# Group 0's probabilities in buffers of their own, and group 1's scores inside group 2's projections

## The edit

Group 0 gets `probs_first` and `bias_first`. TensorE computes both scores of group 1 between the second and the last third of group 2's projections, ahead of group 0's transposes, which from now on wait until group 1's scores were taken out of `ps_att`. VectorE's and ScalarE's lists of slots 1 and 2 are reordered to match: group 1's bias add, maximum and first exponentials stand among group 0's normalisation, copies and contexts. GpSimd's list is as it was. The core of the diff:

```diff
+        probs_first = sb("probs_first", [P, PAIR, HEADS * P])
+        bias_first = sb("bias_first", [P, PAIR, P])
...
+        def probs_of(g):
+            return probs_first if g == 0 else probs
+        def bias_of(g):
+            return bias_first if g == 0 else bias
...
 SyncE
             def load_adjacency(g):
-                if live(g - 1):
+                if g > 1:
                     sp.wait_ge(scores_biased[PAIR - 1], through(g - 1))
...
+            load_adjacency(1)
             move_heads(1)
-            load_adjacency(1)
             move_heads(2)
...
 TensorE
             def transpose_probs(g, b):
                 pe.wait_ge(probs_ready[b], through(g, 2))
+                if g == 0:
+                    pe.wait_ge(scores_biased[b], through(1))
...
 TensorE, first_scores (slot 1)
-                project_qk(2, range(3))
+                project_qk(2, range(2))
+                for b in range(PAIR):
+                    scores(1, b)
+                project_qk(2, range(2, 3))
                 for b in range(PAIR):
                     transpose_probs(0, b)
...
 TensorE, slot_program
                     for b in range(PAIR):
-                        if t == 2:
-                            scores(g_scores, b)
                         output_product(g_attn, b)
...
                     for b in range(PAIR):
                         project_v(t, b)
+                        if t == 2:
+                            transpose_probs(g_scores, b)
                 if t == 2:
-                    transpose_probs(g_scores, 0)
                     transpose_x1(g_attn)
                     context(g_scores, 0)
-                    transpose_probs(g_scores, 1)
                     scores(t, 0)
                     context(g_scores, 1)
...
 ScalarE, first_scores
                 queries_keys_hi(2, 1)
+                up_weight_hi(2)
+                exponentials(1, 0, 0)
+                queries_keys_hi(2, 2)
                 for b in range(PAIR):
                     probsT_out(0, b)
-                queries_keys_hi(2, 2)
-                for b in range(PAIR):
-                    context_hi(0, b)
-                up_weight_hi(2)
+                context_hi(0, 0)
+                exponentials(1, 0, 1)
+                context_hi(0, 1)
...
 ScalarE, slot_program
                     if t == 2:
+                        exponentials(g_scores, 1, half)
                         attention_squares(g_attn, half)
...
                 if t == 2:
-                    probsT_out(g_scores, 0)
+                    for b in range(PAIR):
+                        probsT_out(g_scores, b)
...
 VectorE, first_scores (bias_and_max is now bias_scores and maxima)
                 bias_and_max(0, 1)
-                for b in range(PAIR):
-                    for half in range(2):
-                        normalise(0, b, half)
+                for half in range(2):
+                    normalise(0, 0, half)
+                normalise(0, 1, 0)
+                bias_and_max(1, 0)
+                normalise(0, 1, 1)
+                bias_scores(1, 1)
                 queries_keys_lo(2, 1)
+                maxima(1, 1)
+                queries_keys_lo(2, 2)
+                context_lo(0, 0)
                 queries_keys_hi(2, 0)
                 queries_keys_lo(2, 0)
-                queries_keys_lo(2, 2)
-                for b in range(PAIR):
-                    context_lo(0, b)
+                context_lo(0, 1)
...
 VectorE, slot_program
                     if t == 2:
+                        normalise(g_scores, 0, b)
                         residual1(g_attn, b)
...
                 if t == 2:
-                    for b in range(PAIR):
-                        norm1(g_attn, b)
+                    norm1(g_attn, 0)
...
                     normalise(g_scores, 1, 1)
+                    norm1(g_attn, 1)
                     transposed_x1_lo(g_attn)
```

More of the change, by code:

```diff
@@ L253, in by_dma @@
             return g - 1
+        def probs_of(g):
+            return probs_first if g == 0 else probs
+        def bias_of(g):
+            return bias_first if g == 0 else bias
         def by_head(g, b):
             order = "p (h j r) -> p h j r" if blocks_by_pe(g) else "p (j h r) -> p h j r"
-            return probs[:, b].rearrange(order, h=HEADS, r=TILE)
+            return probs_of(g)[:, b].rearrange(order, h=HEADS, r=TILE)
         def heads_of(g):
@@ L308, in load_adjacency @@
             def load_adjacency(g):
-                if live(g - 1):
+                if g > 1:
                     sp.wait_ge(scores_biased[PAIR - 1], through(g - 1))
-                sp.dma_start(bias[:], group_rows(adj, g)).then_inc(bias_loaded, 16)
+                sp.dma_start(bias_of(g)[:], group_rows(adj, g)).then_inc(bias_loaded, 16)
             def load_residual(g):
@@ L561, in transpose_probs @@
                 pe.wait_ge(probs_ready[b], through(g, 2))
+                if g == 0:
+                    pe.wait_ge(scores_biased[b], through(1))
                 for head in range(HEADS):
-                    mm = pe.transpose(ps_att[b][:, head * P:(head + 1) * P], probs[:, b, head * P:(head + 1) * P], ident[:])
+                    mm = pe.transpose(ps_att[b][:, head * P:(head + 1) * P],
+                                      probs_of(g)[:, b, head * P:(head + 1) * P], ident[:])
                 mm.then_inc(probsT_done[b], 1)
@@ L603, in scores @@
             def scores(g, b):
-                if live(g - 1) and blocks_by_pe(g - 1):
+                if g == 2:
                     pe.wait_ge(probsT_ready[b], through(g - 1))
@@ L843, in probsT_out @@
                 act.wait_ge(probsT_done[b], through(g))
-                act.activation(probs[:, b], ps_att[b][:], ACT.Copy).then_inc(probsT_ready[b], 1)
+                act.activation(probs_of(g)[:, b], ps_att[b][:], ACT.Copy).then_inc(probsT_ready[b], 1)
             def context_hi(g, b):
@@ L966, in slot_program @@
                 for half in range(2):
-                    if live(g_scores) and t > 1:
+                    if live(g_scores) and t > 2:
                         exponentials(g_scores, 0, half)
                     if t == 2:
+                        exponentials(g_scores, 1, half)
                         attention_squares(g_attn, half)
@@ L991, in slot_program @@
                     context_hi(g_scores, 0)
-                    probsT_out(g_scores, 1)
                     transposed_x_hi(t + 1)
@@ L1048, in context_lo, with bias_scores @@
                                   ALU.subtract).then_inc(ctx_lo[b], 1)
-            def bias_and_max(g, b):
+            def bias_scores(g, b):
                 dve.wait_ge(scores_done[b], through(g))
@@ L1054, in bias_and_max, with maxima @@
                 dve.tensor_tensor(by_head(g, b), ps_att[b][:].rearrange("p (h j r) -> p h j r", j=QUARTERS, r=TILE),
-                                  bias[:, b, :].rearrange("p (j r) -> p j r", r=TILE).unsqueeze(1).to_broadcast(
+                                  bias_of(g)[:, b, :].rearrange("p (j r) -> p j r", r=TILE).unsqueeze(1).to_broadcast(
                                       [P, HEADS, QUARTERS, TILE]),
                                   ALU.add).then_inc(scores_biased[b], 1)
+            def maxima(g, b):
                 dve.wait_ge(scores_biased[b], through(g))
@@ L1060, in bias_and_max @@
                                   negate=True).then_inc(max_ready[b], 1)
+            def bias_and_max(g, b):
+                bias_scores(g, b)
+                maxima(g, b)
             def normalise(g, b, half):
```

## The program it belongs to

```python
q = split_heads(x @ wq + bq)          # k and v likewise, 48 features a head
scores = jnp.einsum('bhqd,bhkd->bhqk', q, k) * scaling
scores = scores + attn_bias[:, None, :, :]
attn = jax.nn.softmax(scores, axis=-1)
ctx = jnp.einsum('bhij,bhjd->bhid', attn, v)
attn_out = ctx.transpose(0, 2, 1, 3).reshape(b, n, d) @ wo + bo
x1 = _rmsnorm(x + attn_out, alpha1, gamma1)
ff = jax.nn.silu(x1 @ w1 + b1) @ w2 + b2        # 384 -> 1536 -> 384
y = _rmsnorm(x1 + ff, alpha2, gamma2)
out = _layernorm(x + y)
```

## Baseline

| | us |
|---|---|
| median of 3 runs | 384.99 (384.95 to 386.52) |
| profiled execution, its own time | 383.49 |
| its span on the slowest core | 381.7 (cores 379.5 to 381.7) |
| busy: TensorE (PE) | 364.1 (95%) |
| busy: VectorE (DVE) | 250.1 (66%) |
| busy: ScalarE (ACT) | 210.4 (55%) |
| busy: GpSimd (POOL) | 124.9 (33%) |

### Profiler output for the unedited kernel

One profiled execution on the slowest core, in us unless ns is written; L12 is line 12 of the kernel. 1 busy time (PEld: TensorE's weight loads), 2 busy tenths in 40 slices (PEclk: granted clock), 3 DMA queues, 4 the chain that ended last, 5 costly groups with the idle time before them and its releaser, 6 DMA issues.

```text
span 381.7 us, 7903 instructions; the slowest of 8 cores (379.5 to 381.7 us)
## 1 busy us (share of the span) xinstructions
PE 364.1 (95%) x3147; PEld 356.7 (93%) x3147; DVE 250.1 (66%) x435; ACT 210.4 (55%) x576; POOL 124.9 (33%) x140
## 2 busy tenths in 40 slices
PE   6889989999999999999999999999999899999991
PEld 6889988999999999999999999999999899999991
DVE  3467897595389725985379814989269934765725
ACT  4546877983458534764539444674529712733720
POOL 1134054842613143301623124216021802332502
PEclk9989999999999999999999999999999989999998
DMA  6987239338003480154503381130803071110201
GB/s 171 241 248 237 43 77 288 100 55 245 8 15 102 102 223 3 58 125 156 107 2 110 72 237 27 52 82 10 250 11 82 3 238 26 44 41 2 82 2 41
DMA packets 27093, 38.34 MB, mean 100 GB/s; under 512 B 2864, under 2 KB 23472, under 8 KB 27056
## 3 DMA queue, kind: packets, MB, share of 16 engines
q1 hardware_dynamic: 27056, 37.83, 36.1%
HBM read 25.24 MB, written 9.44 MB: 91 GB/s over the span
## 4 chain that ended last, share of the span: by engine, by line
PE 83%; DVE 6%; ACT 4%; DMA 3%; SPq 2%; issue 1%; POOL 1%; POOLq 0%; ACTq 0%; DVEq 0%
PE ps_work L542 27%; PE ps_rows L740 24%; PE ps_rows L542 14%; PE ps_att L542 7%; PE ps_att L627 5%; DMA xT_early<-in_xT 3%; ACT probs L855 2%; PE ps_work L595 2%; PE ps_work L599 1%; PE ps_att L577 1%; SPq L394 1%; PE ps_att L563 1%; DVE x L1129 1%; ACT squares L883 1%; DVE y L1162 1%
## 5 line engine op out<-in xcount | busy, mean ns | idle before, releaser
L1134 DVE TENSOR_TENSOR h_lo<-h_raw,h_hi 128x512 fp32r<-128x512 f32 x48 | 35.5, 750 | 54.0 <-ACT h_hi L913 54.0
L740 PE MATMUL ps_rows<-w_s_hi,h_lo 128*128 128x384 f32 x192 | 65.9, 343 | 1.9 <-DVE h_lo L1134 1.9
L740 PE MATMUL ps_rows<-w_s_hi,h_hi 128*128 128x384 f32 x192 | 65.3, 340 | 0.0
L740 PE MATMUL ps_rows<-w_s_lo,h_hi 128*128 128x384 f32 x192 | 65.2, 340 | 0.0
L542 PE MATMUL ps_work<-x1T_hi,w_s_lo 128*128 128x256 f32 x228 | 64.5, 283 | 0.0
L542 PE MATMUL ps_work<-x1T_lo,w_s_hi 128*128 128x256 f32 x228 | 64.4, 283 | 0.0
L542 PE MATMUL ps_work<-x1T_hi,w_s_hi 128*128 128x256 f32 x228 | 63.9, 280 | 0.0
L908 ACT ACTIVATE h_raw<-ps_work,cols_s 128x256 f32<-128x256 f32 x76 | 31.9, 471 | 54.1 <-PE ps_work L542 51.6
L855 ACT ACTIVATE probs<-probs,neg_max 128x128 f32<-128x128 f32 x128 | 49.6, 391 | 17.9 <-DVE neg_max L1059 17.9
L542 PEld LDWEIGHTS ps_work<-x1T_hi,w_s_hi 128*128 128x128 f32 x228 | 43.3, 190 | 0.0
L460 POOL TENSOR_SCALAR mean_sq<-sum_sq 128x1 f32<-128x1 f32 x32 | 9.4, 295 | 103.1 <-ACT squares L883 54.9
(11 more groups left out here) (176 smaller groups left out, 942.3 us busy)
## 6 DMA issues: line engine op xcount, KB each, us to landing
probs_blocks<-probs SPq DMA_DIRECT2D x12, 512.0 KB, 4.1
probs<-probs_blocks SPq DMA_DIRECT2D x48, 128.0 KB, 3.8
w_s_raw<-in_w SPq DMA_DIRECT2D x6, 768.0 KB, 10.6
x_in<-in_x SPq DMA_DIRECT2D x8, 384.0 KB, 3.3
x_last<-in_x SPq DMA_DIRECT2D x8, 384.0 KB, 3.2
xT_raw<-in_xT SPq DMA_DIRECT2D x7, 384.0 KB, 4.0
qk_last<-qk_flat SPq DMA_DIRECT2D x42, 64.0 KB, 2.4
out<-y SPq DMA_DIRECT2D x7, 384.0 KB, 2.7
```

The lines of the kernel that those rows point to most:

```text
L740: mm = pe.matmul(ps_rows[b][:, 0:d], h[sta][:, m % H_RING, at:at + P], w2_s[mov][:, 2 * m + j], start=(m == 0 and j == 0 and i == 0), stop ...
L1134: dve.tensor_tensor(h[LO][:, m % H_RING], h_raw[:, m % H_RING], h[HI][:, m % H_RING].bitcast(F32), ALU.subtract).then_inc(h_lo[m], 1)
```

## Measured

New time over old: 1.0132, so slower.

The changed kernel takes 389.99 us (389.67 to 391.73, 4 runs) against 385.35 us (384.95 to 386.52, 4 runs): a ratio of 1.0132, 95% interval 1.0106 to 1.0158. The change is 1.3% slower, and the forecast range ended at 387.0 us.

What follows compares the result with a forecast made beforehand. TensorE was taken to bound the kernel, with at most 2.0 us idle to win; new waits of 0.5, 0.6, 0.1 and 0.7 us sum to 1.9 us, so 385.2 us was expected, between 383.6 and 387.0 us.

Steps and rivals of the forecast that it cites:

- The gap at 55 to 62 us shrinks, and the new order's own waits take as much as it gives back: 1.9 us against 2.0 us.: TensorE around the change: at most 2.0 us idle removed, 1.9 us of new waits; group 1's second context ends about 63.2 us.
- x1T's lo part: TensorE before group 2's first scores: a wait of 0.7 us for the lo part of x1T.
- the output products: TensorE waits 0.6 us for the second output product, its lo part behind the projection split and exponentials.
- the copies of transposed blocks: TensorE waits about 0.5 us for ScalarE's copies, 1.02 us per transposed block, which alternate with the first exponentials.
- x1: TensorE waits 0.1 us for x1 in the new order.
- Group 0's last normalisation comes to about 44.3 us behind group 1's bias add and maximum.: VectorE: bias add (1.23 us) and maximum (1.22 us) go first, so the normalisation done at about 41.6 us comes to 44.3 us.
- Group 1's scores can start at about 39.3 us.: TensorE: both scores of group 1, 1.49 us each, move to about 39.3 us, ahead of group 2's last third of projections.
- Stages after it pass a shift on unchanged, as TensorE is full there.: Stages after group 1's second context (about 63.2 us, before 63.1 us): TensorE is full, so a shift passes on unchanged.
- The strongest way to end slower is VectorE's longer queue in group 1's stage, 387 us.: Group 1's stage: VectorE's longer queue delays second output product and x1 by 1 us more each; slower by over 0.5%: 0.20.

## Looking back

### Why the prediction was wrong

The main cause of the 1.3%: the change brought three queues of other engines into the path, and the largest is a collision. GpSimd's subtraction for the last third of w1 came to run on top of group 0's last normalisation on VectorE, which took 2.3 to 3.5 us on the eight cores in place of 0.69 us, held up group 1's second bias add and with it group 0's transposes by 2.2 to 2.8 us on seven cores, and on four of these TensorE's clock fell behind the gap. With the subtraction held back until that normalisation was done, and nothing else, the ratio to the kernel before went from 1.0132 to 1.0072; with one more GpSimd subtraction of the same size put beside group 0's normalisations in the kernel before, and nothing else, it rose from 1 to 1.0087. The late load of w2 took about 0.35% (1.0072 to 1.0037 when ScalarE split the second third of w2 behind group 2's first exponentials and so no longer waited for it). The loads ahead of the small copies that group 1's scores read, with a second GpSimd addition on the normalisations, took 0.38% (1.0043 to 1.0005 when these loads and that addition were put behind, in a second pair of runs). The three steps add up to 1.33%, and by the intervals each is uncertain by 0.2 to 0.4%.

- *The gap at 55 to 62 us shrinks, and the new order's own waits take as much as it gives back: 1.9 us against 2.0 us.* The sum holds once the three queues are out of the way, though its terms were off by 0.1 to 0.3 us each, partly against one another. The waits left then are 0.9 us for x1T's lo part (0.7 us forecast), 0.7 us for the output products (0.6 us), 0.2 us for the copies of transposed blocks (0.5 us) and none for x1 (0.1 us), 1.8 us on each core, where the kernel before had 1.2, 0.5 and 0.2 us. The kernel so mended is at 1.0005 of the time before. It also spares group 0's normalisations GpSimd's addition to the residual, but that is hardly a gain of its own: in the kernel before this addition lengthened one of them on every core, to between 0.8 and 2.2 us, and TensorE did not wait for it on any. So the forecast of 385.2 us priced the new order alone, and the changed kernel is not the new order alone.
- *Group 0's last normalisation comes to about 44.3 us behind group 1's bias add and maximum.* This step failed. The place was about right: it began at 44.54 us on a core whose first scores came 1.1 us later than on the core that the forecast was read from. The length was not: it was laid out as in an undisturbed row, 0.69 us, and took 3.48 us. The forecast spoke of ScalarE's copies and exponentials but not of the split of w1's last third in the same list, which had been moved ahead of them and which releases GpSimd. The trace of the kernel before already had such a case: a normalisation of 1.22 us at 37.60 us, beside GpSimd's addition to the residual from 36.44 to 38.28 us.
- *Group 1's scores can start at about 39.3 us.* They did (40.34 us on that later core), but what they need was not priced: six small copies, the last of them issued at 35.4 to 38.1 us, behind 1.5 MB of other loads. On the slowest core this cost nothing in the kernel after, but up to 0.9 us on others, and 3.6 us on one core once the collision was gone.
- *Stages after it pass a shift on unchanged, as TensorE is full there.* This step failed too. From group 2's first scores to the first product with w2 the kernel before took 23.3 to 23.4 us on every core, the changed one 24.5 to 25.0 us on six of eight. A full TensorE said that nothing was late there before, not how much slack ScalarE had. On the core that the forecast was read from it had waited 0.7 us for w2 already, and the new order put the value projection that releases this load later in TensorE's list.
- *The strongest way to end slower is VectorE's longer queue in group 1's stage, 387 us.* VectorE was the engine, but not through the length of its list: with the collision gone, the same list cost at most 0.3 us on the two cores where no load was late (54.7 and 54.8 us against 54.5 to 54.7 us from group 0's first scores to the first product with w2).
- *TensorE's clock* was not in the sum. On the slowest core it was granted 0.58 for 3.4 us behind the 2.6 us gap; group 0's second transposes took 1.43 us there, against 1.06 us on the three cores that kept the full clock behind such a gap. It fell on five of eight cores, and on none of the kernel before in these stages (36 to 66 us).

On that collision the Trainium skill's page "SBUF — State Buffer", section "SBUF: two separate sides", says that an instruction of GpSimd that reads SBUF and one of VectorE with two SBUF inputs exclude each other for the whole instruction. The trace agrees: the normalisation ended 0.55 us behind GpSimd's subtraction, in the changed kernel and in the kernel before with one subtraction more, while a bias add of the kernel before, which reads PSUM, took 1.23 us with the same subtraction beside it.

### What to carry to other kernels

When a list is reordered, follow not only the instructions that the change is about, but also those it slides past, and what each releases on engines whose own list was not touched: here one moved split on ScalarE put a GpSimd instruction on top of VectorE's work. Check for each early start which transfers it needs, and how much lies ahead of them in the queue. That the bottleneck engine is full in a stage shows that its suppliers were in time, not that they have slack.

### What the runs showed of the hardware

Where the loads of the residual and of the row vectors were issued behind the small copies of 64 KB between partitions, all six landed within 2.3 to 3.3 us of their issue, on every core. Where these loads went ahead, single copies took up to 6.2 us in the kernel before, up to 6.9 us in the changed one, and up to 7.0 us in the latter with GpSimd's subtraction held back.

TensorE's clock did not follow the length of a gap alone. In the changed kernel four cores had it at the lower level for a time behind a wait of 2.2 to 2.8 us, and three kept 1.00 behind one of 2.2 to 2.7 us. The eighth, core 0, waited 0.9 us for the small copies and later 0.2 us behind the bias add; in between, from 42.3 to 45.3 us, it was granted 0.50. The clock also fell without a gap in the records. With the subtraction held back, ScalarE's split of w2 later and the small copies first, core 0 was busy for the whole of 37.4 to 42.4 us, and still had 0.52 granted from 40.4 us on, after the 48 products of group 1's scores; core 1 did the same work at 1.00. It cost core 0 about 1.4 us (32.8 us from group 0's to group 2's first scores, where the others had 31.4 to 31.7 us). The Trainium skill's page "TensorE: Matmul & The Clock Gate", section "What's actually happening", describes a half-rate state that activity releases. For the slowest core of the changed kernel the trace agrees: it was at the lower level behind the 2.6 us gap and back at 1.00 from 54 us on. Why core 0 fell without a gap, and why three cores did not fall behind theirs, stays open.
